# A first stage with narrower comparisons, and the convolutions' lists made inside the two GIN layers

**Trace summary.** One profiled execution on the slowest core, in us unless ns is written; L12 is line 12 of the kernel. 1 busy time (PEld: TensorE's weight loads), 2 busy tenths in 40 slices (PEclk: granted clock), 3 DMA queues, 4 the chain that ended last, 5 costly groups with the idle time before them and its releaser, 6 DMA issues. The chain is left out here.

```text
span 3901.7 us, 102065 instructions
## 1 busy us (share of the span) xinstructions
PE 3613.5 (93%) x24664; PEld 3245.9 (83%) x24764; DVE 3366.3 (86%) x9995; ACT 3082.4 (79%) x7263; POOL 2253.9 (58%) x2520
## 2 busy tenths in 40 slices
PE   2699999999999899999999999997999987888888
PEld 2699999999999788888888888886888886887887
DVE  6899999999999588888888888886888886888888
ACT  0688888888888699999999999996777775666666
POOL 6555555555555344444444444444777776777776
PEclk9999999999999999999999999998999998999999
DMA  1455555554555477877877777775777776999998
GB/s 31 126 164 166 164 162 166 165 162 162 167 165 162 162 249 251 250 246 250 249 250 249 251 251 247 250 250 165 233 225 226 227 224 200 301 302 299 302 302 285
DMA packets 389430, 844.55 MB, mean 216 GB/s; under 512 B 69499, under 2 KB 70912, under 8 KB 389346
## 3 DMA queue, kind: packets, MB, share of 16 engines
q1 hardware_dynamic: 310664, 667.95, 49.6%
q0 software_dynamic: 76448, 174.95, 18.4%
q10 hardware_dynamic: 2266, 1.06, 0.1%
HBM read 535.57 MB, written 308.51 MB: 216 GB/s over the span
## 5 line engine op out<-in xcount | busy, mean ns | idle before, releaser
L1498 POOL DMA_INDIRECT c_gat<-g_rows,c_ix x882 | 921.6, 1045 | 339.5 <-issue 221.2
L1253 POOL DMA_INDIRECT b_gat<-h,b_ix x588 | 608.7, 1035 | 273.7 <-POOL b_ix L1250 150.6
L1019 POOL DMA_INDIRECT a_xg<-in_x_dram,a_ix x588 | 591.0, 1005 | 274.5 <-POOL a_ix L1016 150.7
L48 PE MATMUL a_psB<-w_hi,a_at_lo 128*128 128x256 f32 x1568 | 514.1, 328 | 0.3 <-DVE a_at_lo L1080 0.3
L1599 PE MATMUL c_psT<-c_hot,c_gat_lo 128*128 128x480 f32 (+13 forms) x1470 | 488.5, 342 | 0.0
L1599 PE MATMUL c_psT<-c_hot,c_gat_hi 128*128 128x480 f32 (+13 forms) x1470 | 451.0, 327 | 0.0
L49 PE MATMUL a_psB<-w_lo,a_at_hi 128*128 128x256 f32 x1568 | 441.2, 281 | 0.0
L50 PE MATMUL a_psB<-w_hi,a_at_hi 128*128 128x256 f32 x1568 | 440.9, 281 | 0.0
L1608 PE MATMUL c_psZ<-wg,c_sums 128*128 128x128 f32 x3136 | 428.0, 280 | 0.9 <-ACT c_zs L1564 0.9
L1512 DVE TENSOR_SCALAR c_hot<-iota,key_c 128x480 fp32r<-128x480 f16 (+7 forms) x882 | 402.2, 503 | 12.5 <-PEq L757 12.5
L1588 PE MATMUL c_psT<-ident,c_own 128*128 128x128 f32 x1568 | 255.1, 286 | 163.1 <-DVE c_gat_lo L1517 149.7
(11 more groups left out here) (183 smaller groups left out, 10927.4 us busy)
## 6 DMA issues: line engine op xcount, KB each, us to landing
h<-a_hout SPq DMA_DIRECT2D x196, 512.0 KB, 3.1
b_own<-h SPq DMA_DIRECT2D x196, 512.0 KB
c_own<-g_rows SPq DMA_DIRECT2D x392, 256.0 KB
x<-b_xs SPq DMA_DIRECT2D x196, 256.0 KB, 2.0
g_rows<-b_hn SPq DMA_DIRECT2D x196, 256.0 KB, 3.6
g_rows<-c_res SPq DMA_DIRECT2D x196, 256.0 KB
c_xs<-x SPq DMA_DIRECT2D x196, 256.0 KB
a_xg<-in_x_dram SPq DMA_DIRECT2D x195, 256.0 KB, 3.4
```

Of the source, the lines that this page charges most:

```text
L48: nc.tensor.matmul(acc, lo, moving_hi, start=start, stop=False)
L1019: pool.indirect_dma_start(xg[:, r, T + w, :], None, x, bass.IndirectOffsetOnAxis(ap=ix[:, r, w:w + 1], axis=0)).then_inc(gath_loaded[r], 16)
L1253: pool.indirect_dma_start(gat[:, r, w, :], None, h1, bass.IndirectOffsetOnAxis(ap=ix[:, r, w:w + 1], axis=0)).then_inc(gath_loaded[r], 16)
L1498: pool.indirect_dma_start(gat[:, r, w, :], None, g, bass.IndirectOffsetOnAxis(ap=ix[:, r, w:w + 1], axis=0)).then_inc(gath_loaded[r], 16)
```

**Starting point.**

| what | value |
|---|---|
| time, median of 3 runs | 3907.21 us (3899.39 to 3909.68) |
| the profiled execution's own time | 3904.54 us |
| span of the profile | 3901.7 us |
| busy over the span | TensorE (PE) 93%, VectorE (DVE) 86%, ScalarE (ACT) 79%, GpSimd (POOL) 58% |
| the first stage's last operation of VectorE ends (rsdeg) | 105.13 us |
| first operation of the first layer | 109.41 us |
| matching of the convolutions' lists on VectorE | 85.59 to 92.85 us |
| first layer's last ScalarE operation, its store following | 1304.65 us, 0.60 us long |

**Computes.**

```python
def _gin_conv(x, edge_index, Wa, ba, Wb, bb):
    agg = jax.ops.segment_sum(x[src], dst, num_segments=x.shape[0])
    h = jnp.maximum((x + agg) @ Wa + ba, 0.0)
    return h @ Wb + bb

def _gcn_layer(x, W, b, src, dst, deg_inv_sqrt, n_nodes):   # src, dst with self loops
    msg = (x @ W)[src] * (deg_inv_sqrt[src] * deg_inv_sqrt[dst])[:, None]
    return jax.ops.segment_sum(msg, dst, num_segments=n_nodes) + b

h = jnp.maximum(_layernorm(x), 0.0)
x = x + gin(jnp.maximum(gin(h), 0.0))          # 128 -> 256 -> 256 -> 256 -> 128
h = jnp.maximum(_layernorm(x), 0.0)
x = x + relu(gcn(relu(gcn(h))))                # deg_inv_sqrt = rsqrt(in-degree + 1)
```

**Patch.** In the first stage the upper one-hot comparison has 11 columns a window in place of 32; the columns beyond are zeroed once by GpSimd. Each window's matmul writes its own 32 partitions of PSUM instead of adding into one group, so that the copied counts have 96 partitions, and the spreading matrix is made in three parts to match. The 18 indirect gathers of the convolutions' lists leave the first stage; two gathers of 9 * 128 elements a row stand behind the gathers of the first layer. The inverse root stands at the end of VectorE's work in the first layer. The matching (`pack`) stands in VectorE's first step of the second layer, the turning behind TensorE's last step of it, with a flag of the convolutions' own.

```diff
+    HI = WP[0] * T // 16
-        iota_hi = sb("iota_hi", [P, W, 32], BF16)
+        iota_hi = sb("iota_hi", [P, W, HI], BF16)
...
+                made(pool.memset(hot_hi[:, :, :, :], 0.0))
...
-                for kind in (1, 0):
-                    for k in range(9):
-                        pool.indirect_dma_start(run_c[:, kind, k, :], None, lists[kind],
-                                                bass.IndirectOffsetOnAxis(ap=start_c[0:GB, k:k + 1], axis=0)
-                                                ).then_inc(run_c_in, 16)
...
-                        ins = nc.tensor.matmul(bank[k][0:32, at:at + 16], hot_hi[:, u, j, :], hot_lo[:, u, j, :],
-                                               start=w == 0, stop=w == W - 1)
+                        ins = nc.tensor.matmul(bank[k][32 * w:32 * w + 32, at:at + 16], hot_hi[:, u, j, :],
+                                               hot_lo[:, u, j, :], start=True, stop=True)
...
-                        hot_hi[:, u, :, :].rearrange("p (s w) a -> p s w a", w=W),
-                        hi_i[:, at].rearrange("p (s w) -> p s w", w=W).unsqueeze(3).to_broadcast([P, CT, W, 32]),
-                        iota_hi[:, :, :].unsqueeze(1).to_broadcast([P, CT, W, 32]), ALU.is_equal).then_inc(hot_ready, 1)
+                        hot_hi[:, u, :, 0:HI], wide(hi_i[:, at], HI),
+                        iota_hi[:, 0, :].unsqueeze(1).to_broadcast([P, CT * W, HI]), ALU.is_equal).then_inc(hot_ready, 1)
...
-                inverse_root(nc, dve, c, deg, sqdeg, rs0, d, 9 + NB + 9)
# gin_first, GpSimd and VectorE, behind their pipelines
+                for kind in (1, 0):
+                    pool.indirect_dma_start(c["run_c"][:, kind, :], None, tables["lists"][kind],
+                                            bass.IndirectOffsetOnAxis(ap=c["start_c"][0:sh.GB, 0:1], axis=0)
+                                            ).then_inc(c["run_c_in"], 16)
+                inverse_root(nc, dve, c, c["deg"], c["sqdeg"], rs0, root_step, 0)
# gin_second, VectorE: called in its first step, behind the one-hots of tile 0 and ahead of its gat_lo
+                def pack():
+                    nc.vector.memset(ones[:, :], 1.0).then_inc(matched_c_ready, 1)
+                    dve.wait_ge(c["run_c_in"], 16 * 2)
+                    ...   # keys_c, srcs_c, lo_c, in_c (9), held_c, matched_c, as before in the first stage
...
+                    if isinstance(s, int) and s == -2:
+                        pack()
# gin_second, VectorE, behind its pipeline
+                dve.wait_ge(turned_c, 1)
+                nc.vector.tensor_scalar(c["flag_c"][:, 0:1], psC[:, 0:1], float(sh.E), None, ALU.is_equal).then_inc(d, 1)
+                for head in (True, False):
+                    nc.vector.tensor_copy(of_four(c["idx_c"], head), turned_four(0, head)).then_inc(d, 1)
+                    ...   # key_c and flag_c_int likewise
# gin_second, TensorE, behind its pipeline
+                pe.wait_ge(held_c_ready, 1)
+                pe.wait_ge(matched_c_ready, 2)
+                pe.wait_ge(a_full, S * 2)
+                pe.wait_ge(bt_ready, S)
+                for part, tile in ((0, srcs_c), (1, held_c)):
+                    for k in range(9):
+                        nc.tensor.matmul(psA[part][:, k * GB:(k + 1) * GB], tile[:, k, :], c["ident"][0:GB, 0:GB],
+                                         is_transpose=True, start=True, stop=True)
+                nc.tensor.matmul(psC[:, 0:1], ones[:, :], matched_c[:, :], start=True, stop=True).then_inc(turned_c, 1)
```

More of the change, by code:

```diff
@@ L179, in graph_kernel @@
             "rsdeg": sb("rsdeg", [P, sh.S * T]),
+            "deg": sb("deg", [P, sh.S * T]),
+            "sqdeg": sb("sqdeg", [P, sh.S * T]),
             "sp_passed": ctx.enter_context(nc.semaphore("sp_passed")),
             "pool_passed": ctx.enter_context(nc.semaphore("pool_passed")),
+            "start_c": sb("start_c", [sh.SB, 1], I32),
+            "base_c": sb("base_c", [sh.GB, 9]),
+            "run_c": sb("run_c", [sh.GB, 2, 9 * P], I32),
+            "run_c_in": ctx.enter_context(nc.semaphore("run_c_in")),
+            "flag_c": sb("flag_c", [P, 2]),
+            "flag_c_int": sb("flag_c_int", [P, 1], I32),
             "flag": sb("flag_f", [P, 2]),
@@ L190, in graph_kernel @@
         nc.all_engine_barrier()
-        general_pass(nc, sh, c, tables, "g1", x, tables["sum128"], D, normed=True)
+        general_pass(nc, sh, c, tables, "g1", x, tables["sum128"], D, normed=True, flag_int=c["flag_int"])
         gin_first(nc, sh, c, tables, x)
-        general_pass(nc, sh, c, tables, "g2", tables["h1"], tables["sum256"], DH, normed=False)
+        general_pass(nc, sh, c, tables, "g2", tables["h1"], tables["sum256"], DH, normed=False, flag_int=c["flag_int"])
         gin_second(nc, sh, c, tables, x)
-        general_pass(nc, sh, c, tables, "g3", tables["g1"], tables["sum128"], D, normed=False)
+        general_pass(nc, sh, c, tables, "g3", tables["g1"], tables["sum128"], D, normed=False, flag_int=c["flag_c_int"])
         gcn(nc, sh, c, tables, "c1", tables["g1"], c["wg"][:, 0, :], c["bg1"], out=tables["g2"], final=False)
-        general_pass(nc, sh, c, tables, "g4", tables["g2"], tables["sum128"], D, normed=False)
+        general_pass(nc, sh, c, tables, "g4", tables["g2"], tables["sum128"], D, normed=False, flag_int=c["flag_c_int"])
         gcn(nc, sh, c, tables, "c2", tables["g2"], c["wg"][:, 1, :], c["bg2"], out=out, final=True)
@@ L230, in prepare @@
         base = sb("base", [SB, G + 1])
-        base_c = sb("base_c", [GB, 9])
-        later = sb("later", [SB, 9])
         row = sb("row", [SB, G + 1])
@@ L238, in prepare @@
         start_i = sb("start_i", [SB, G], I32)
[L239 to L247, removed]
         run = sb("run", [SB, 2, G, P], I32)
@@ L261, in prepare @@
         hot_lo = sb("hot_lo", [P, 2, CT * W, 16], BF16)
[L262 to L267, removed]
+        spread_at = sb("spread_at", [32 * W, 4, P])
+        spread = sb("spread", [32 * W, 4, P], BF16)
+        counts = sb("counts", [32 * W, S, 16], BF16)
         pad_src = sb("pad_src", [1, sh.PAD], I32)
@@ L282, in prepare @@
                                                             sem("p_spread_done"))
-        run_c_in, chain_c, held_c_ready, turned_c = sem("p_run_c_in"), sem("p_chain_c"), sem("p_held_c"), sem("p_turned_c")
         deg_ready, root_ready, d = sem("p_deg"), sem("p_root"), sem("p_dve")
@@ L313, in _ @@
                                allow_small_or_imprecise_dtypes=True))
-                made(pool.iota(iota_hi[:, :, :], pattern=[[-WP[0] * T // 16, W], [1, 32]], base=0, channel_multiplier=0,
+                made(pool.iota(iota_hi[:, :, :], pattern=[[0, W], [1, HI]], base=0, channel_multiplier=0,
                                allow_small_or_imprecise_dtypes=True))
+                made(pool.memset(hot_hi[:, :, :, :], 0.0))
                 made(pool.iota(iota_lo[:, :], pattern=[[1, 16]], base=0, channel_multiplier=0,
@@ L321, in _ @@
                 for k in range(9):
-                    made(pool.iota(base_c[:, k:k + 1], pattern=[[0, 1]], base=T * Q0[k], channel_multiplier=4 * R,
+                    made(pool.iota(c["base_c"][:, k:k + 1], pattern=[[0, 1]], base=T * Q0[k], channel_multiplier=4 * R,
                                    allow_small_or_imprecise_dtypes=True))
-                made(pool.iota(later[:, :], pattern=[[P, 9]], base=0, channel_multiplier=0,
-                               allow_small_or_imprecise_dtypes=True))
                 pool.wait_ge(consts, n_consts[0])
@@ L339, in _ @@
                                                 ).then_inc(run_in, 16)
-                pool.wait_ge(start_ready, 2)
-                for kind in (1, 0):
-                    for k in range(9):
-                        pool.indirect_dma_start(run_c[:, kind, k, :], None, lists[kind],
-                                                bass.IndirectOffsetOnAxis(ap=start_c[0:GB, k:k + 1], axis=0)
-                                                ).then_inc(run_c_in, 16)
             @block.sync
@@ L398, in _ @@
                     nc.scalar.activation(counts[:, lo:hi, :].rearrange("p s b -> p (s b)"),
-                                         bank[k][0:32, 0:(hi - lo) * 16], ACT.Copy).then_inc(bank_read, 1)
+                                         bank[k][0:32 * W, 0:(hi - lo) * 16], ACT.Copy).then_inc(bank_read, 1)
                 act.wait_ge(deg_ready, NB)
-                nc.scalar.activation(sqdeg[:, :], deg[:, :], ACT.Sqrt).then_inc(root_ready, 1)
+                nc.scalar.activation(c["sqdeg"][:, :], c["deg"][:, :], ACT.Sqrt).then_inc(root_ready, 1)
                 act.wait_ge(bias_in, 16)
@@ L448, in _ @@
                     ins.then_inc(spread_done, 1)
[L449 to L456, removed]
+                pe.wait_ge(matched_ready, 1)
+                nc.tensor.matmul(bank[7][:, 0:1], ones[0:SB, :], matched[:, 0:1], start=True, stop=True).then_inc(summed, 1)
             @block.vector
@@ L485, in _ @@
```

(99 more changed lines are left out.)

**Predicted.** VectorE was taken to pace the first stage, where no layer can begin. Loop 12.5 us plus 13 us behind it gave 25.5 us, less 1.5 us: 24 us saved, 3883 us, 8 times in 10 between 3874 and 3893 us.

**After the run.** New time over old: 0.9956, so close to no change.

The changed kernel took 3890.61 us (median of 5 runs, 3883.90 to 3892.26) against 3907.08 us before (5 runs): ratio 0.9956, 95% interval 0.9943 to 0.9970, 16.5 us less. Faster both times; by how much is less sharp than one interval says, and the experiments show why.

A forecast was written before the change was run, and what follows sets the result against it.

The forecast's parts named there:

- The loop: First stage: first comparison falls to about 0.63 us, a pass from 2.24 to 1.33 us, level with TensorE; saves about 12.5 us.
- The rest of the first stage: Behind the loop, about 6.5 us stay of the old 19.5 us; that saves 13 us more.
- GpSimd's memset: Early in the first stage, the larger memset on GpSimd may cost 0.5 us.
- The moved work: Inverse root, matching and turning, taken out of the first stage, mostly find idle time in the GIN layers.
- The inverse root: 8.05 us behind VectorE's last subtraction of the first layer, with 8.83 us idle there: 0 to 1 us shows.
- The matching: 7.3 us where VectorE waits 7.32 us for the second layer's first gathered rows: 0.5 us shows.
- The turning: Falls behind TensorE's last tile, under the last stores; about 5.6 us if it all showed.
- the deduction of 1.5 us: Taken off the 25.5 us saving for showing moved work and the larger memset, leaving 24 us.
- The other side: Loop stays at 2.24 us a pass (saving 13 us) and all moved work shows, 21 us: about 3915 us.

The follow-up runs named there:

- second comparison: The changed kernel run once more, nothing left out or moved, against the kernel before: 3898.52 us against 3905.09 us, ratio 0.9982 (0.9972 to 0.9993).

**Why the prediction was right in its direction and too hopeful in its size.**

**The main cause.** The kernel became faster because the first layer can begin at 85.6 us instead of 109.4 us: 14 passes of two VectorE comparisons shrank from 2.24 to 1.32 us each, and the convolutions' lists and the inverse root left the stage. By the traces that is 12.9 us and 13.7 us, less 2.8 us by which the loop begins later. The kernel gained less than that, because each of the 196 steps of the first layer got 53 ns longer (5.990 to 6.043 us), 10.4 us in all. That is not the moved work but the place of the layer's tiles in SBUF: the new lasting tiles push them 15,648 bytes up. An unused tile of 32 bytes in the kernel before, with no instruction added, gave the same 6.043 us and made the layer 11.5 us longer; 736 unused bytes in the changed kernel, which make the shift 16,384 bytes, gave 5.990 us back.

**Forecast and measurement.** 3883 us was forecast, 24 us less, in a range of 3874 to 3893 us. Measured were 3890.61 us, 16.5 us less, and in a second comparison 3898.52 us, 6.6 us less. Up to the first convolution the traces show 10.9 and 9.6 us. The convolutions vary by more than the remainder: with unchanged code and place they took 1216.4 to 1240.0 us together in three profiles of the kernel before (two of them with padding in the first layer), and 1218.0 to 1236.5 us in five of the changed kernel (three of them with padding or the memset later). That the first comparison lies inside the range was therefore in part luck: of the 15.5 us between the two profiled spans 4.6 us stand in the convolutions and did not repeat, and 3907.08 us less the 10.9 us of the other stages is 3896.2 us, above the range, as the second comparison is.

**The loop: right in VectorE's pace, wrong in TensorE's.** 0.63 us were forecast for the narrow comparison and 1.33 us a pass; 0.64 and 1.32 us were measured. (2.24 us less the 0.93 us that the comparison was to lose is 1.31 us, and 14 times 0.91 us is 12.7 us where the forecast has 12.5 us: slips without weight.) It had TensorE level with VectorE at 1.29 us a pass; TensorE fell to 0.56 us, which changed nothing, since TensorE now waits 0.75 us for VectorE in each pass.

**The rest of the first stage: right.** Behind the loop 6.5 us were expected in place of 19.5 us; from the end of the last comparison at 75.61 us to the end of the key at 81.46 us it was 5.85 us.

**GpSimd's memset: six times too cheap.** The forecast gave it 0.5 us. It cost 2.9 us: put behind the gathers of the runs, it let the first layer begin at 82.70 us in place of 85.59 us. It held up VectorE's first comparison, which took 2.46 us beside the smaller GpSimd operations of before and 5.61 us with the 2.33 us memset among them; the same comparison of the next column took 0.52 us behind the memset. The Trainium skill states the mechanism in "SBUF — State Buffer", section "Who interferes with whom": a VectorE instruction in a two-port mode and a GpSimd instruction share a pair of ports, and the second to come is blocked fully. The trace agrees as to who was blocked: the comparison ended at 12.00 us, behind the end of the memset at 11.01 us, and before the change, without the memset, at 8.85 us, while the memset took 2.33 us beside it and 2.36 us where VectorE waited for data. Why a comparison that the trace starts at 6.39 us came second to a memset that starts at 8.68 us, no run shows.

**The moved work: right.** The inverse root, 8 us behind the last subtraction of the first layer, was expected to show by 0 to 1 us and showed by 0.95 us in the changed kernel with 736 unused bytes, where the steps took what they took before. The matching was to cost 0.5 us: the second layer's first gathered rows are split 8.11 us after its first operation, before 8.06 us. The turning ends 1.0 us ahead of ScalarE's last work of the layer.

**The step that failed** is the deduction of 1.5 us for all that the change costs elsewhere. It priced the moved work and the memset, and put a change in the layers' own steps at nothing, without a reason. The term that was missing is the 10.4 us of the first layer's steps, with 0.9 us more ahead of the first of them; with 736 unused bytes both are gone.

**The other side** was a loop that stays at 2.24 us a pass with all moved work showing, 3915 us. Neither came about: the loop shrank and 1 us of 21 us showed.

**What stays open.** Which place costs what. The steps by shift of the first layer's tiles against the kernel before:

| shift, bytes | 0 | 32 | 64 | 15,648 | 15,680 | 16,384 |
|---|---|---|---|---|---|---|
| step, us | 5.990 | 6.043 | 6.030 | 6.043 | 6.003 | 5.990 |
| start to start of two matmuls of 256 columns, ns | 118.0 | 119.4 | 118.9 | 119.5 | 118.7 | 118.0 |

Of the two kernels, the one before had 0, 32 and 64 unused bytes, the changed one 0, 32 and 736. 15,648 bytes were seen in three profiles with the same result. A multiple of 64 bytes is not enough (64 costs 40 ns), and 64 and 15,680 bytes, alike within 128, differ. All tiles of the layer moved together, so no run tells whose place it is. In the second layer, whose tiles moved by the same 15,648 bytes, the steps stayed at 6.830 to 6.833 us. The Trainium skill, "SBUF — State Buffer", section "Who interferes with whom", says that TensorE never waits for another engine at SBUF; by that the loss would lie in its own reads, which no run here shows or excludes.

**What to carry to other kernels.**

A layer that TensorE fills without a gap has no slack when its matmuls get slower, and moving its tiles in SBUF can do that, as here in the first layer (0.9% of a step), though not in the second: when a change adds lasting tiles ahead of a layer, compare its step time, not only its waits, and try a few bytes of padding. Work moved out of a first stage is nearly free where the receiving engine's idle time is read at that very place in the trace. Where late stages vary by 10 us and more from one execution to the next, judge a change of 10 us by the stages of two traces as well as by the medians.

**What the runs showed of the hardware that had not been expected.**

- The place of a layer's tiles in SBUF changes how fast TensorE gets through its matmuls, by up to 0.9% of a step (5.990 to 6.043 us), at a granted clock of 1.00 and with no idle time, and steadily from step 41 to step 180.
- The 42 small matmuls of a pass take 0.56 us instead of 1.29 us when the three windows of a tile write three groups of 32 partitions with one matmul each, where they accumulated into one group before. The granted clock was 1.00 in both loops. Both the groups and the accumulation changed together, so the part of each is not known. The Trainium skill, "TensorE: Matmul & The Clock Gate", section "Part 3: Packing small matmuls — row/col tiling", says that matmuls at different tile positions of the array run concurrently. The trace agrees as far as it goes, with 42 matmuls in 0.56 us in place of 1.29 us.
- A memset of 2688 bf16 elements on GpSimd (2.33 us) lengthened a VectorE operation by 3.15 us.
- The first convolution took 598.7 and 614.0 us in two profiles with the same code at the same place; what makes the difference, no run shows.
